# A mixer and a six-layer MLP on eight cores: GELU's full result in PSUM, weight remainders on VectorE, and another order of the down steps

## The diff under test

The full GELU result of every unit whose `h_lo` VectorE makes is written to PSUM, into the second half of the bank that holds the up step's sum, and not to SBUF; units whose `h_lo` GpSimd makes keep their slots in SBUF, now half as wide. Up steps go round four PSUM banks from layer 0's block on, where there were two. All `w_lo` behind the first four come from VectorE. In the part of a layer in which up steps serve both row tiles, the down step of A stands two up tiles behind instead of one, and the down steps of B are spread over the up steps.

```diff
--- before.py
+++ after.py
@@ -58,6 +58,7 @@
         return 7 if L == 0 else 3
 
     LATE_DOWN = 6
+    LAG = 2
     H_SLOTS = 5
     W1_SLOTS = 4
     PROD_SLOTS = 3
@@ -86,11 +87,13 @@
         next_b = K - lag_b
         for t in range(K, NH):
             order.append(("up", t, BOTH))
-            if K < t < NH - 1:
-                order.append(("down", t - 1, A))
-            while next_b < min(t - 1, LATE_DOWN):
+            if t >= K + LAG:
+                order.append(("down", t - LAG, A))
+            if next_b < min(t - LAG, LATE_DOWN) and (t < K + LAG or next_b <= LATE_DOWN * (t - K) // (NH - K)):
                 order.append(("down", next_b, B))
                 next_b += 1
+        order += [("down", b, B) for b in range(next_b, LATE_DOWN)]
+        order += [("down", t, A) for t in range(NH - LAG, NH - 2)]
         order += [("down", LATE_DOWN, B), ("down", NH - 2, A), ("down", LATE_DOWN + 1, B), ("down", NH - 1, A)]
         for t in range(LATE_DOWN + 2, NH):
             if t == NH - 2 and L < NL - 1:
@@ -139,7 +142,7 @@
 
         if item in EARLY_SPLITS:
             return "dve" if item[2] >= 2 else "pool"
-        return "pool" if item[0] == "w2" and item[2] % 2 == 0 else "dve"
+        return "dve"
 
     hi_no, lo_no, w1_slot = {}, {}, {}
     lo_count = {"pool": 0, "dve": 0}
@@ -163,6 +166,18 @@
             h_no[L, t, who] = h_count[e]
     unit_list = [(L, t, who) for L in range(NL) for t, who in units(L)]
 
+    def in_sbuf(L, t, who):
+
+        return lo_engine(L, t, who) == "pool"
+
+    def h_bank(n):
+
+        return (2, 3)[n % 2] if n <= plain(0) else (1, 5, 2, 3)[n % 4]
+
+    def bank_before(n):
+
+        return next((m for m in range(n - 1, 0, -1) if h_bank(m) == h_bank(n)), None)
+
     def unit_of(L, t, X):
         return (L, t, X) if t < plain(L) else (L, t, BOTH)
 
@@ -182,7 +197,7 @@
         xT_lo = sb("xT_lo", [P, LC, 2 * P], F32R)
         h_hi = sb("h_hi", [P, NH, 2 * P], F32R)
         h_lo = sb("h_lo", [P, NH, 2 * P], F32R)
-        h_full = sb("h_full", [P, H_SLOTS, 2 * P])
+        h_full = sb("h_full", [P, H_SLOTS, P])
         y1 = sb("y1", [P, NT, D])
         base = sb("base", [P, NT, D])
         xn = sb("xn", [P, NT, D])
@@ -245,7 +260,7 @@
         ps_o, ps_s = ps[:, O_BANK, :], ps[:, S_BANK, :]
 
 
-        H_BANKS, T_BANK, T_BANK_DVE, ACC_BANKS = (Y_BANK + 2, Y_BANK + 3), O_BANK, C_BANK, (S_BANK, Y_BANK)
+        T_BANK, T_BANK_DVE, ACC_BANKS = O_BANK, C_BANK, (S_BANK, Y_BANK)
 
         def y_bank(unit):
 
@@ -361,9 +376,13 @@
         def hidden_lo(eng, L, t, who):
 
             eng.wait_ge(gelu_done, up_no[L, t, who])
-            n, c = up_no[L, t, who] - 1, cols(who)
+            n, c = up_no[L, t, who], cols(who)
             wide = c.stop - c.start
-            eng.tensor_tensor(h_lo[:, t, c], h_full[:, n % H_SLOTS, 0:wide], h_hi[:, t, c].bitcast(F32), ALU.subtract
+            if in_sbuf(L, t, who):
+                full = h_full[:, (h_no[L, t, who] - 1) % H_SLOTS, :]
+            else:
+                full = ps[:, h_bank(n), 2 * P:2 * P + wide]
+            eng.tensor_tensor(h_lo[:, t, c], full, h_hi[:, t, c].bitcast(F32), ALU.subtract
                               ).then_inc(h_ready[lo_engine(L, t, who)], 1)
 
         block = ctx.enter_context(nc.Block())
@@ -517,9 +536,14 @@
                 n = up_no[L, t, who]
                 if n == 1:
                     pe.wait_ge(y_used, 4 * NT - 2)
-                if n > 2:
-                    pe.wait_ge(gelu_done, n - 2)
-                bank = H_BANKS[n % 2]
+                old = bank_before(n)
+                if old and in_sbuf(*unit_list[old - 1]):
+                    pe.wait_ge(gelu_done, old)
+                elif old:
+                    pe.wait_ge(h_ready["dve"], h_no[unit_list[old - 1]])
+                elif n > 2:
+                    pe.wait_ge(y_used, 4 * NT)
+                bank = h_bank(n)
                 if who != BOTH:
                     pe.wait_ge(dma_w1[(t // 4) % 2], 16 * (2 * L + t // 8 + 1))
                     for c in range(LC):
@@ -654,13 +678,16 @@
                 n, c = up_no[L, t, who], cols(who)
                 wide = c.stop - c.start
                 act.wait_ge(up_done, n)
-                if n > H_SLOTS:
-                    old = unit_list[n - 1 - H_SLOTS]
-                    act.wait_ge(h_ready[lo_engine(*old)], h_no[old])
                 bias = b1[:, NH * L + t:NH * L + t + 1]
-                source = ps[:, H_BANKS[n % 2], 0:wide]
+                source = ps[:, h_bank(n), 0:wide]
+                into = ps[:, h_bank(n), 2 * P:2 * P + wide]
+                if in_sbuf(L, t, who):
+                    k = h_no[L, t, who]
+                    if k > H_SLOTS:
+                        act.wait_ge(h_ready["pool"], k - H_SLOTS)
+                    into = h_full[:, (k - 1) % H_SLOTS, :]
                 act.activation(h_hi[:, t, c], source, ACT.Gelu, bias=bias)
-                act.activation(h_full[:, (n - 1) % H_SLOTS, 0:wide], source, ACT.Gelu, bias=bias
+                act.activation(into, source, ACT.Gelu, bias=bias
                                ).then_inc(gelu_done, 1)
 
             def rows_out(L, X):
@@ -816,14 +843,9 @@
                         hidden_lo(pool, L, t, A)
                     if L == 0 and t == 2:
                         variance_power(L, B)
-                if L:
-                    split_lo(pool, ("w2", L, 2))
-                split_lo(pool, ("w2", L, 4))
                 residual(L, A)
-                split_lo(pool, ("w2", L, 6))
                 residual(L, B)
                 if L < NL - 1:
-                    split_lo(pool, ("w2", L + 1, 0))
                     variance_power(L + 1, A)
```

## What the kernel has to compute

```python
x = x + tanh(g_xattn) * mixer(ctx, ctx, layernorm(x), ssm_kernel, D)   # a causal long convolution of products
h0 = layernorm(x)
y = h0
for i in range(6):                                   # x: (8, 256, 512); W1: 2048 x 512, W2: 512 x 2048
    h = gelu(y @ W1[i].T + B1[i])
    y = h @ W2[i].T + B2[i] + y
    if i < 5:
        y = layernorm(y) * LN_G[i] + LN_B[i]
out = x + tanh(g_ffn) * y                            # all in float32
```

## The kernel as it stood

| | |
|---|---|
| time, median of 3 runs (lowest, highest) | 369.72 us (367.64, 370.04) |
| profiled execution: its span on the slowest core | 367.7 us (cores from 362.7 us) |
| busy: PE, PEld, DVE, ACT, POOL | 324.5, 283.2, 256.5, 196.8, 157.3 us |
| granted TensorE clock | full in nearly every slice behind the first quarter |
| h_lo on DVE (L366) | 101 instructions, 81.6 us, 815 ns in the mean |
| w_lo of W1 on DVE (L355) | 40 instructions, 64.8 us, 1620 ns in the mean |
| w_lo of W2 on POOL (L355) | 24 instructions, 59.0 us, 2444 and 2472 ns in the mean |
| GELU, rounded and full (L662, L663) | 118 each, 51.4 and 50.8 us |
| one-tile up matmuls (L530) | 24 of them in a row: 2.93 us |
| DMA | 57.59 MB, 157 GB/s in the mean |

### Its profile

One profiled execution on the slowest core, in us unless ns is written; L12 is line 12 of the kernel. 1 busy time (PEld: TensorE's weight loads), 2 busy tenths in 40 slices (PEclk: granted clock), 3 DMA queues, 4 the chain that ended last, 5 costly groups with the idle time before them and its releaser, 6 DMA issues.

```text
span 367.7 us, 5556 instructions; the slowest of 8 cores (362.7 to 367.7 us)
## 1 busy us (share of the span) xinstructions
PE 324.5 (88%) x1984; PEld 283.2 (77%) x1984; DVE 256.5 (70%) x367; ACT 196.8 (54%) x380; POOL 157.3 (43%) x141
## 2 busy tenths in 40 slices
PE   4697859899999978999879999879999789998896
PEld 4484648788889877888768888768898778886794
DVE  3579987786467877467984578784678774679921
ACT  3064122948248674177674278653486751686430
POOL 3476644612022762025580236550228620259920
PEclk9599887999999999999999999999999999999999
DMA  7880032465933669207399127398036693063001
GB/s 161 299 253 11 1 114 72 168 240 180 223 122 123 222 233 319 107 2 211 134 319 267 71 101 234 123 316 229 3 122 223 228 284 146 0 208 136 3 0 59
DMA packets 11291, 57.59 MB, mean 157 GB/s; under 512 B 1792, under 2 KB 1792, under 8 KB 5120
## 3 DMA queue, kind: packets, MB, share of 16 engines
q1 hardware_dynamic: 11232, 57.22, 47.3%
q0 software_dynamic: 32, 0.00, 0.3%
HBM read 56.70 MB, written 0.52 MB: 156 GB/s over the span
## 4 chain that ended last, share of the span: by engine, by line
PE 50%; DVE 34%; ACT 6%; issue 4%; DMA 3%; POOL 1%; ACTq 0%; POOLq 0%; DVEq 0%
DVE h_lo L366 15%; DVE w_lo L355 10%; PE ps L557 10%; PE ps L559 8%; PE ps L558 8%; PE ps L530 7%; PE ps L542 4%; PE ps L544 4%; PE ps L543 4%; DVE w_lo_b L355 3%; PE ps L489 3%; DMA skip_sb<-skip 3%; ACT h_full L663 3%; DVE summed L876 2%; ACT w_hi_a L650 1%
## 5 line engine op out<-in xcount | busy, mean ns | idle before, releaser
L366 DVE TENSOR_TENSOR h_lo<-h_full,h_hi 128x256 fp32r<-128x256 f32 (+1 forms) x101 | 81.6, 815 | 44.9 <-ACT h_full L663 44.9
L662 ACT ACTIVATE h_hi<-ps,b 128x256 fp32r<-128x256 f32 (+1 forms) x118 | 51.4, 435 | 89.4 <-PE ps L544 65.8
L542 PE MATMUL ps<-xT_hi,w_hi 128*128 128x256 f32 x296 | 82.5, 279 | 0.0
L543 PE MATMUL ps<-xT_lo,w_hi 128*128 128x256 f32 x296 | 82.3, 278 | 0.0
L544 PE MATMUL ps<-xT_hi,w_lo 128*128 128x256 f32 x296 | 82.2, 278 | 0.0
L355 DVE TENSOR_TENSOR w_lo<-w_raw,w_hi 128x1024 fp32r<-128x1024 f32 x40 | 64.8, 1620 | 7.5 <-ACT w_hi L650 7.5
L543 PEld LDWEIGHTS ps<-xT_lo,w_hi 128*128 128x128 f32 x296 | 55.8, 189 | 3.1
L542 PEld LDWEIGHTS ps<-xT_hi,w_hi 128*128 128x128 f32 x296 | 55.6, 188 | 3.3
L544 PEld LDWEIGHTS ps<-xT_hi,w_lo 128*128 128x128 f32 x296 | 55.6, 188 | 0.0
L557 PE MATMUL ps<-w_hi_a,h_hi 128*128 128x512 f32 x96 | 41.9, 437 | 10.5 <-DVE h_lo L366 10.4
L663 ACT ACTIVATE h_full<-ps,b 128x256 f32<-128x256 f32 (+1 forms) x118 | 50.8, 431 | 0.0
(11 more groups left out here) (91 smaller groups left out, 476.3 us busy)
## 6 DMA issues: line engine op xcount, KB each, us to landing
w_raw<-w SPq DMA_DIRECT2D x48, 1024.0 KB, 6.8
vec_b<-bias SPq DMA_DIRECT2D x6, 256.0 KB, 10.8
vec_gamma<-gamma SPq DMA_DIRECT2D x5, 256.0 KB, 8.3
vec_beta<-beta SPq DMA_DIRECT2D x5, 256.0 KB, 9.2
lags<-taps SPq DMA_DIRECT2D x4, 256.0 KB, 9.6
ca<-ctx_in SPq DMA_DIRECT2D x2, 256.0 KB, 6.4
y<-x SPq DMA_DIRECT2D x2, 256.0 KB, 8.6
mixed_out<-base SPq DMA_DIRECT2D x2, 256.0 KB, 2.1
```

Source lines behind the costliest of these rows:

```text
L366: eng.tensor_tensor(h_lo[:, t, c], h_full[:, n % H_SLOTS, 0:wide], h_hi[:, t, c].bitcast(F32), ALU.subtract).then_inc(h_ready[lo_engine(L, ...
L542: pe.matmul(acc_h, hi, xT_hi[:, c, :], start=(c == 0), stop=False)
L543: pe.matmul(acc_h, hi, xT_lo[:, c, :], start=False, stop=False)
L662: act.activation(h_hi[:, t, c], source, ACT.Gelu, bias=bias)
```

## Expected

The prediction took TensorE's steps, 47.1 us of a 52.0 us layer, as the bound. Saving 3 us in five layers and 2 us in the first makes 17 us, of which it took 16: 354 us, range 346 to 363.

## Timing with the edit

Faster: a run takes 7.1% less time than it did.

The kernel takes 342.56 us (median; 341.98 to 344.03) where the one before took 369.88 (369.72 at first): a ratio of 0.929, 95% interval 0.925 to 0.933. The forecast was 354 us with 346 to 363; the kernel became faster, by more than was forecast.

A forecast was written before the change was run, and what follows sets the result against it.

The forecast's parts named there:

- TensorE's own steps bound a layer at 47.1 us: Layers behind the first: up steps 17.9 and 5.9 us, down steps 22.4, turns 0.9, together 47.1 us, unchanged.
- 5 us a layer are stalls: Layers behind the first: a layer takes 52.0 us against 47.1 of steps; PE waits mostly for VectorE's h_lo.
- The stalls come from GpSimd stretching VectorE: VectorE beside GpSimd's w_lo of 2.50 us: an h_lo takes 1.51 us instead of 0.41 alone.
- VectorE's capacity hardly changes: VectorE, each layer: gains 4.8 us of work from four w_lo, loses about as much or more of stretching.
- the slack of the down step: Down steps follow their up step 2.1 us later, room for one and a half w_lo before an h_lo.
- A stall of 2 us stays in each layer: Start of each layer: residual sums fall where VectorE makes xT_lo and the first splits; 2 us of stall left.
- Three us a layer in five layers and 2 us in the first, less one in all: Whole kernel: the expected saving, 17 us summed over the layers, of which 16 us was taken.
- The strongest way to slower: Up steps t = 3 to 10: VectorE late by 4 us or more, about 375 us; slower by over 1% 0.05.

## Afterwards

### Why the kernel gained more than the prediction gave it

The forecast was 354 us, the kernel takes 342.56. The main cause of the measured gain: VectorE's h_lo, the subtraction that gives the remainder of GELU's result and that TensorE's down steps wait for, is no longer stretched by GpSimd. Before, an h_lo of two row tiles took 0.41 us alone and 0.83 us in the mean, and the longest of all took 2.6 us; TensorE waited 23.0 us for h_lo in 28 places. With GELU's full result in PSUM none of the 101 h_lo takes over 0.43 us, in any run, however busy GpSimd is, and in the kernel after TensorE waits 0.9 us for h_lo. That part alone, with its four banks, took 347.1 to 348.7 us. Moving the w_lo, the weight remainders, off GpSimd alone, which leaves GpSimd less to stretch with, took 354.2. The gains of these two parts, 21 to 23 and 16 us, do not add up: together they are more than the 27 us of the whole change. The new order with the four banks alone, with h_lo in SBUF and the w_lo on GpSimd, showed no gain (52.6 to 53.2 us a layer in the mean of three cores, 52.2 before). All together 342.6 us from 369.9.

How the stretching works shows in the trace of before: GpSimd's w_lo runs from 171.55 us for 2.50 us, to 174.05; the h_lo started at 172.82 and took 1.51, to 174.33. It is done 0.28 us after GpSimd's end, less than the 0.41 that it takes alone: it stood still until GpSimd's instruction was all but through. Of the 29 lengthened h_lo of two row tiles in that trace, 27 end 0.28 or 0.29 us behind the end of a GpSimd instruction. The other two, beside GpSimd's multiplication of the residual sums by the gate in the last layer, took 0.83 us and ended 0.6 us before it did. The Trainium skill, "SBUF — State Buffer", in its section on who interferes with whom, calls the port pair that VectorE and GpSimd share an exclusive lock held for a whole instruction, and in the section on the two separate sides counts a VectorE instruction with two SBUF inputs among those that need it, against a GpSimd instruction that reads SBUF. The traces agree in the main: xT_lo and w_lo, with two SBUF inputs, are stretched beside GpSimd (1.50 instead of 0.68 us, 1.8 to 2.3 instead of 1.21), h_lo with one input in PSUM in no run. The two h_lo that ended before GpSimd's instruction did not wait for the whole of it.

Point by point:

- TensorE's own steps bound a layer at 47.1 us, and 5 us a layer are stalls: right. From turn to turn a layer took 52.2 us before (the prediction read 52.0), and layers 1 to 4 now take 47.0 us each.
- The stalls come from GpSimd stretching VectorE: right. Moving the w_lo from GpSimd to VectorE alone gave 15.7 us (369.9 to 354.2).
- VectorE's capacity hardly changes, because the stretching that goes away is worth as much as the work that comes or more, and what changes is the slack of the down step: wrong in what it made of this. VectorE's busy time fell from 37.0 to 33.9 us a layer with four more w_lo to make, 4.8 us of work, so by an estimate from these two about 8 us of stretching went away. And the slack is not what paid: with the old order the changed kernel took 343.4 us against 342.6, 0.5 us a layer.
- A stall of 2 us stays in each layer, as the residual sums now fall where VectorE makes the first h_lo and w_lo: this is the step that failed. None stayed in layers 1 to 4. The residual sums do stretch the second xT_lo (1.50 us) and the first w_lo (1.8 to 2.1 us) there, but not the h_lo between them. The prediction valued the move of GELU's result into PSUM only for the two further banks; that an h_lo with one input in PSUM is no longer stretched it put at nothing, without a reason. Where h_lo kept reading SBUF the stall does appear: with the w_lo moved alone TensorE waited 0.76 and 1.21 us there, 2.0 us a layer. With the whole change except that the result stayed in SBUF, a layer took 1 us more than with the whole change and the last one 3.4 us more, and the kernel took 350.1 us, inside the range of the forecast.
- Three us a layer in five layers and 2 us in the first, less one in all: measured 5.2 in each of four layers, 3.5 in the last and 3.6 in the first. The 2 us missing in each of the four are the stall above.
- The strongest way to slower, VectorE late by 4 us behind the residual sums and then twelve w_lo and eight h_lo, 18 us of its work, in 18 us of TensorE: it did not come. Ten w_lo, not twelve, fall in those eight up steps (t = 3 to 10), which makes 15.4 us by the same prices. VectorE had short idle times in the middle of the layer, and TensorE's waits for w_lo are 1.1 us in two places in the whole kernel, in the first and the last layer.

What stays open: how much of the PSUM part is the two further banks. The new order and four banks, with the result in SBUF, showed no gain while GpSimd made its w_lo, but two banks with the result in PSUM were not tried.

### What to carry to other kernels

Before work is given to GpSimd because it is idle, look at VectorE's instructions that lie beside it: if their length depends on what GpSimd does (0.41 us alone, 1.5 beside it), the work that GpSimd takes over is paid for on VectorE, here 15.7 us for 22 subtractions. Where one input of such an instruction can stay in PSUM, as h_lo's here, it keeps its length (0.43 us at most), and the same GpSimd work becomes nearly free (344.7 us with the w_lo put back on GpSimd, 342.6 without). When a forecast counts a stall that is left over, it has to ask of every instruction in it whether the change keeps it from being stretched.

### What the hardware showed that was not expected

The full GELU written to PSUM takes no longer than to SBUF: 451 ns for two row tiles, 467 before. VectorE reads its input from PSUM as fast as from SBUF: 417 ns in the mean, 0.41 to 0.43 us for an undisturbed one from SBUF. And the standing still goes both ways: the steps of GpSimd's residual sums (128x512 multiplications and additions) took 2.1 to 2.3 us where a w_lo of VectorE was already under way, and 1.3 to 1.7 otherwise.
